# Two-layer attention kernel: score products on 64 rows of the array instead of 128

## The edit

The queries are kept once, in both halves' partitions of one tile, without zeros, as the keys are; all four chunks of 512 queries have a place of their own. A first score product contracts 48 partitions, a second one 50 (48 and the two with the maxima), starting at partition 0 or 64. In a max unit the two halves take turns, so that neighbouring products lie in different halves; in the second scores the halves alternated before. The zeroing of `qs` on POOL, the reloads of query chunks while layer 0 runs and the waits for a free place go; all four chunks are staged in the front. In `Plan` a score product counts half its PE time, and the order of events is worked out anew with that. Layer 1's softmax attention uses the same functions and tiles.

```diff
 K_RUNS = ((0, True, 3), (0, True, 2), (0, True, 1))
 PRODUCTS = sum(count for _, _, count in Q_RUNS)
 SCORE_ROWS = PRODUCTS * D
+SHIFT_ROWS = 2
 
 STORED, STAGED = 16 * len(Q_RUNS), 16 * 2
 SM_SCALE = float(1.0 / np.sqrt(D))
...
         loads(sp, 0)
 
         for half in range(2):
-            sp.dma_start(ks[64 * half + SCORE_ROWS:64 * half + 64], ones).then_inc(ones_placed, 16)
+            sp.dma_start(ks[64 * half + SCORE_ROWS:64 * half + SCORE_ROWS + SHIFT_ROWS], ones).then_inc(ones_placed, 16)
 
 
         for u in range(U + 1):
...
                 n, y = u // 2, u % 2
                 sp.wait_ge(split, u + 1)
                 write_parts(sp, parts_dram[y, :, :, n * CH:(n + 1) * CH], parts[:, u % PR], K_RUNS if y else Q_RUNS, stored[y])
-            if u == 0:
-
-                sp.wait_ge(rows_set, 1)
-            else:
+            if u > 0:
                 n, y = (u - 1) // 2, (u - 1) % 2
                 columns = slice(n * CH, (n + 1) * CH)
                 sp.wait_ge(stored[y], STORED * (n + 1))
                 if y:
                     stage_parts(sp, rows_of[1], parts_dram[1, :, :, columns], n, k_staged[n])
-                elif n < 2:
+                else:
                     stage_parts(sp, rows_of[0], parts_dram[0, :, :, columns], n, q_staged[n])
         sp.wait_ge(ones_placed, 32)
 
...
         ch.then(pool.memset(c["future"][:], 0.0))
         ch.then(pool.affine_select(out=c["future"][:], in_=c["future"][:], compare_op=ALU.is_ge, fill=MASKED,
                                    base=0, pattern=[[-1, P]], channel_multiplier=1))
-        pool.memset(qs[:].rearrange("p b s a t -> p (b s a t)").bitcast(F32), 0.0).then_inc(rows_set, 1)
-        pool.wait_ge(rows_set, 1)
         pool.memset(values[:, :, :, D:D + 1], 1.0).then_inc(ones_set, 1)
         pool.wait_ge(ones_set, 1)
 
...
                 squared[n] = act + SQUARE_NS
             self.events.append(("network", len(self.ring) - 1))
 
-        def place_free():
-            cq = jobs[first[0][0]][0]
-            return 0 if cq < 2 else moved.get((cq - 1) * NQ - 1, NEVER - STAGE_NS) + STAGE_NS
-
         def unit_ready(at=0):
             return max(at, unit_seen[len(self.units) - 2] if len(self.units) >= 2 else 0)
 
...
             columns = {"turn": P, "norm": 2 * W, "fc": 8 * W, "sums": 4 * T * P}.get(kind, 4 * W)
             if kind == "max":
                 columns = HALVES * what[3] * len(what[0])
-            pe += columns * PE_NS + PASS_NS
+            pe += columns * (PE_NS / 2 if kind == "max" else PE_NS) + PASS_NS
             read = {"max": columns, "turn": P, "norm": W // 2}.get(kind, W)
             dve = max(dve, pe + LAND_NS) + DVE_NS + read * DVE_COLUMN_NS
             unit_seen.append(dve + SEEN_NS)
...
                 k = s // SB
                 n, (t, skip, masked) = groups[k]
                 columns = self.HB * (W - skip)
-                pe = now + columns * PE_NS + PASS_NS
+                pe = now + columns * PE_NS / 2 + PASS_NS
                 act = max(act, product_seen[k - RING] if k >= RING else 0)
                 use_bank(("scores", s, None), columns)
                 scores_seen.append(ring_seen[-1])
...
 
     diagonal = {} if late_rows else {k: i for i, k in enumerate(k for k, (_, g) in enumerate(groups) if g[2])}
 
-    def place(cq):
-
-        return cq % qs.shape[2]
+    def rows(half, shifted):
+
+        return slice(64 * half, 64 * half + SCORE_ROWS + (SHIFT_ROWS if shifted else 0))
 
     def slot(u):
 
...
         def _(sp):
             if before:
                 before["sync"](sp)
-            freed = []
+            if more_loads:
+                more_loads(sp)
             for kind, e in events:
                 if kind == "unit" and units[e][0] == "turn":
 
...
                     sp.wait_ge(unit_used, e + 1)
                     for half in range(2):
                         row = 64 * half + SCORE_ROWS
-                        sp.dma_start(qs[row:row + 2, half, place(cq), 2 * j:2 * j + 2, :].rearrange("o b q -> o (b q)"),
+                        sp.dma_start(qs[row:row + SHIFT_ROWS, cq, 2 * j:2 * j + 2, :].rearrange("o b q -> o (b q)"),
                                      max_rows[half * R:(half + 1) * R, n % 2, :]).then_inc(max_loaded[n % 2], 16)
-
-                    for e in freed:
-                        sp.wait_ge(weighed, plan.last[e] + 1)
-                        more_queries(sp, jobs[e][0] + 2)
-                    freed = []
-                elif kind == "move" and more_queries and jobs[e][1] == NQ - 1 and jobs[e][0] + 2 < NC:
-                    freed = [e]
             for n in range(2):
                 sp.wait_ge(max_loaded[n], MAX_LOADED * len(jobs) // 2)
 
...
                     if kc not in k_here:
                         pe.wait_ge(*k_staged[kc])
                         k_here.add(kc)
-                    for half in range(2):
-                        for m, pr in enumerate(prs):
+                    for m, pr in enumerate(prs):
+                        for half in range(2):
                             ins = pe.matmul(ps[:, bank + half, m * w:(m + 1) * w],
-                                            qs[:, half, place(cq), 2 * j + pr, i * P:(i + 1) * P],
-                                            ks[:, 2 * j + pr, kc * CH:kc * CH + w], start=(m == 0), stop=masked is None,
-                                            skip_group_check=True)
+                                            qs[rows(half, False), cq, 2 * j + pr, i * P:(i + 1) * P],
+                                            ks[rows(half, False), 2 * j + pr, kc * CH:kc * CH + w],
+                                            start=(m == 0), stop=masked is None, skip_group_check=True)
                     if masked is not None:
                         for half in range(2):
                             ins = pe.matmul(ps[:, bank + half, 0:len(prs) * w].rearrange("p (m w) -> p m w", w=w)[:, :, masked:],
...
                     pe.wait_ge(exped, b - SRING + 1)
                 bank = ps[:, bank_of(b), :].rearrange("p (h q) -> p h q", h=HB)
                 for m, pr in enumerate(prs):
-                    ins = pe.matmul(bank[:, m, skip:W], ks[:, 2 * j + pr, t * P:(t + 1) * P],
-                                    qs[:, half, place(cq), 2 * j + pr, skip:W],
+                    ins = pe.matmul(bank[:, m, skip:W], ks[rows(half, True), 2 * j + pr, t * P:(t + 1) * P],
+                                    qs[rows(half, True), cq, 2 * j + pr, skip:W],
                                     start=(m == 0), stop=not (masked and late_rows), skip_group_check=True)
                 if masked and late_rows:
                     ins = pe.matmul(bank[:, :, skip:skip + masked], identb[:], late_rows(HB),
...
         with ExitStack() as ctx0:
             w0 = Core(nc, ctx0)
             wo, bout = w0.sb("wo0", [P, P]), w0.sb("bout", [P, P])
-            qs = w0.sb("qs", [P, 2, 2, H // 2, CH], BF16)
+            qs = w0.sb("qs", [P, NC, H // 2, CH], BF16)
             G = F0 // P
             cols, fcT, projT = w0.sb("cols0", [P, S]), w0.sb("fcT", [P, F0]), w0.sb("projT", [P, G, P])
 
...
                 w0, ps, c, x_chunks, others, weights, qs, ks, rows_in(qs), a["ones"], wqkv, bias, bias_v, bout,
                 w_fc, w_proj, fbT, v, x, xn, cols, hidden, tern, m1, values, parts_dram, q_staged[0], k_staged[0])
 
-            def more_queries(sp, n):
-
-                stage_parts(sp, rows_in(qs)[0], parts_dram[0, :, :, n * CH:(n + 1) * CH], n, q_staged[0][n])
-                for half in range(2):
-                    rows = slice(64 * half + SCORE_ROWS, 64 * half + SCORE_ROWS + 2)
-                    sp.dma_start(qs[rows, half, n % 2], a["zeros"]).then_inc(q_staged[0][n], 16)
-                if n == NC - 1:
-                    sp.dma_start(norms.g1[:], a["g1"].partition_broadcast(P)).then_inc(norms.g1_in, 16)
-                    sp.dma_start(pick[:], a["pick"]).then_inc(first_in, 16)
-                    sp.dma_start(wf[:], a["softmax_weights"].rearrange("p (n d) -> p n d", n=5)).then_inc(first_in, 16)
+            def next_layer_loads(sp):
+                sp.dma_start(norms.g1[:], a["g1"].partition_broadcast(P)).then_inc(norms.g1_in, 16)
+                sp.dma_start(pick[:], a["pick"]).then_inc(first_in, 16)
+                sp.dma_start(wf[:], a["softmax_weights"].rearrange("p (n d) -> p n d", n=5)).then_inc(first_in, 16)
 
             attention(nc, w0, ps, "a0", EVERY, c, qs, ks, values,
                       (lambda i, kc, w: c["future"][:], None),
-                      wo, x, x, [(sem, STAGED + (16 * 2 if n >= 2 else 0)) for n, sem in enumerate(q_staged[0])],
-                      full(k_staged[0]), more_queries, before=front, base_ready=(biased, 1),
+                      wo, x, x, full(q_staged[0]), full(k_staged[0]), next_layer_loads, before=front, base_ready=(biased, 1),
                       network=(cols, fcT, projT, hidden, tern, m1, uT, gate, tern_made), aside=norms.early())
 
 
```

(19 more changed lines are left out.)

## The computation

```python
def _L0_attn_ref(x, Wqkv, bqkv, Wout, bout):        # x: (1, 2048, 128); 16 heads of 8
    qkv = (x @ Wqkv + bqkv).reshape(B, S, 3, H, D)
    q, k, v = (qkv[:, :, 0], qkv[:, :, 1], qkv[:, :, 2])
    scores = jnp.einsum('bthd,bshd->bhts', q, k * softmax_scale)
    scores = scores + causal_mask                    # -10000 above the diagonal
    attention = jax.nn.softmax(scores, axis=-1)
    context = jnp.einsum('bhts,bshd->bthd', attention, v)
    return context.reshape(B, S, E) @ Wout + bout
...
x = x + _L0_attn_ref(xn, ...) + _L0_ffn_ref(xn, ...)     # relu squared, ternary weights
xn = _layernorm(x, axis=-1)
x = x + _L1_attn_ref(xn, ...) + _L1_ffn_ref(xn, ...)     # linear attention; then a block with
                                                         # causal softmax attention and 8 experts
```

## The kernel as it stood

| what | before |
|---|---|
| span of the profile, slowest core | 747.6 us |
| spans of the 8 cores | 735.0 to 747.6 us |
| PE busy | 655.1 us (88%) |
| DVE busy | 521.8 us (70%) |
| ACT busy | 416.9 us (56%) |
| L868 DVE reduction of two banks, 336 of them | 380.2 us busy, mean 1171 ns |
| L803 ACT exponential, 768 | 342.1 us busy, mean 515 ns |
| L757 PE probabilities with values, 1792 | 172.9 us busy |
| granted TensorE clock, mean of the core | 0.95 |

### One profiled run, no edit

One profiled execution on the slowest core, in us unless ns is written; L12 is line 12 of the kernel. 1 busy time (PEld: TensorE's weight loads), 2 busy tenths in 40 slices (PEclk: granted clock), 3 DMA queues, 4 the chain that ended last, 5 costly groups with the idle time before them and its releaser, 6 DMA issues. The chain is left out here.

```text
span 747.6 us, 12072 instructions; the slowest of 8 cores (735.0 to 747.6 us)
## 1 busy us (share of the span) xinstructions
PE 655.1 (88%) x4658; PEld 305.5 (41%) x4658; DVE 521.8 (70%) x809; ACT 416.9 (56%) x925; POOL 120.6 (16%) x146
## 2 busy tenths in 40 slices
PE   2618999999999999999999999998777569999398
PEld 1314545333353333343333333322365315565287
DVE  6857788878888878888787777724087497761154
ACT  2411665667757667676777767777524305547242
POOL 4882222111110100101002010021113200000000
PEclk9967999999999999999999999999879799999589
DMA  6898002000000400000000000000065910000250
GB/s 139 169 266 180 3 1 46 2 1 1 2 2 1 73 0 2 0 1 1 2 1 1 1 1 1 1 2 1 0 188 133 229 18 2 2 1 3 74 184 8
DMA packets 37960, 32.64 MB, mean 44 GB/s; under 512 B 7496, under 2 KB 37080, under 8 KB 37608
## 3 DMA queue, kind: packets, MB, share of 16 engines
q1 hardware_dynamic: 36240, 31.01, 17.5%
q10 hardware_dynamic: 1664, 0.86, 0.5%
HBM read 21.76 MB, written 9.96 MB: 42 GB/s over the span
## 5 line engine op out<-in xcount | busy, mean ns | idle before, releaser
L868 DVE TENSOR_REDUCE a_part_max<-psum 128x2 f32<-128x1024 f32 (+2 forms) x336 | 380.2, 1171 | 83.2 <-PE psum L689 44.1
L803 ACT ACTIVATE a_probs<-psum 128x512 f32<-128x512 f32 (+8 forms) x768 | 342.1, 515 | 172.3 <-PE psum L737 116.1
L737 PE MATMUL psum<-qs,ks 128*128 128x512 bf16 (+3 forms) x640 | 174.1, 350 | 8.7 <-ACT a_probs L803 7.7
L683 PE MATMUL psum<-ks,qs 128*128 128x512 bf16 (+3 forms) x640 | 164.0, 353 | 18.8 <-DVE values L274 16.4
L757 PE MATMUL psum<-a_probs,values 128*9 128x512 f32 (+15 forms) x1792 | 172.9, 460 | 0.7 <-POOL a_probs L835 0.5
L683 PEld LDWEIGHTS psum<-ks,qs 128*128 128x128 bf16 x640 | 52.0, 99 | 125.8 <-issue 55.4
L737 PEld LDWEIGHTS psum<-qs,ks 128*128 128x128 bf16 x640 | 59.4, 99 | 107.3 <-ACT a_probs L803 68.6
L835 POOL TENSOR_SCALAR_AFFINE_SELECT a_probs<-a_probs 128x512 f32<-128x512 f32 x64 | 40.9, 639 | 244.6 <-ACT a_probs L803 244.6
L757 PEld LDWEIGHTS psum<-a_probs,values 128*9 128x9 f32 x1792 | 26.6, 88 | 47.4 <-issue 30.8
L897 DVE RECIPROCAL a_rden<-psum 128x16 f32<-128x16 f32 (+1 forms) x20 | 4.9, 247 | 55.6 <-PE psum L700 55.4
L683 PE MATMUL psum<-ks,qs_own 128*128 128x512 bf16 x96 | 29.7, 392 | 12.3 <-issue 6.3
(11 more groups left out here) (208 smaller groups left out, 569.4 us busy)
## 6 DMA issues: line engine op xcount, KB each, us to landing
ks<-parts SPq DMA_DIRECT2D x16, 384.0 KB, 7.6
parts<-p_parts SPq DMA_DIRECT2D x8, 384.0 KB, 8.1
qs<-parts SPq DMA_DIRECT2D x8, 384.0 KB, 8.2
parts<-p_parts SPq DMA_DIRECT2D x8, 256.0 KB, 8.1
tables<-in_tables SPq DMA_DIRECT2D x1, 2048.0 KB, 9.9
parts<-parts SPq DMA_DIRECT2D x4, 384.0 KB, 4.1
moe_raw<-in_wg SPq DMA_DIRECT2D x8, 192.0 KB, 5.7
moe_raw<-in_wu SPq DMA_DIRECT2D x8, 192.0 KB, 5.8
```

Of the source, the lines that this page charges most:

```text
L683: ins = pe.matmul(ps[:, bank + half, m * w:(m + 1) * w], qs[:, half, place(cq), 2 * j + pr, i * P:(i + 1) * P], ks[:, 2 * j + pr, kc * CH: ...
L737: ins = pe.matmul(bank[:, m, skip:W], ks[:, 2 * j + pr, t * P:(t + 1) * P], qs[:, half, place(cq), 2 * j + pr, skip:W], start=(m == 0), st ...
L803: act.activation(probs[:, k % RING, half, prs[0]:prs[-1] + 1, skip:W], ps[:, bank_of(b), :].rearrange("p (h q) -> p h q", h=HB)[:, :, skip:W],
L868: dve.tensor_reduce(part_max[:, b, :, kc].rearrange("p (h m i) -> p h m i", h=2, m=2)[:, :, prs[0]:prs[-1] + 1, i], ps[:, bank:bank + 2, 0 ...
```

## Expected

The prediction took TensorE as the bound where the change acts, with DVE next. Its terms, 38 + 15 + 9 - 3 = 59 us off 748.7, gave 690 us, range 664 to 724.

## On the chip

Change in run time: +10.9%.

The changed kernel takes 830.76 us (median of 11 runs) against 750.50 us (10 runs): a ratio of 1.1085, interval 1.1037 to 1.1134, slower by 11%. In some runs of either kernel the cores of one die or of both are granted a lower clock and the time is some per cent longer: ratios leave these runs out, and where an experiment has no ratio, the times named are those of its other, undisturbed runs, if it has any. All eight cores became slower, with mean clocks in the profiled run of 0.80 to 0.83 instead of 0.95 to 0.96.

The account below looks back on a forecast made before the run.

Parts of the forecast that it names:

- TensorE is the bound and DVE comes next: Layer 0, 80 to 440 us: TensorE busy for about 119 of 120 us, DVE next at 82% busy.
- Products of the two halves run side by side: Score products: neighbours in different array halves overlap, cutting first scores by about 80 us and second scores by 50 of TensorE.
- DVE reaches 92%: Layer 0 up to 440 us: DVE goes from 82% to 92% busy, so 360 us become about 322.
- 38 us in the main part and 15 at the end of layer 0: Layer 0: 38 us saved up to 440 us, and about 15 from 440 to 540 us, where ACT is next.
- Staging two more query chunks comes out near zero: In the front: staging two more query chunks, against no zeroing and fewer chunks later, costs about nothing net.
- About 9 us go in layer 1: Layer 1, 75 us with TensorE busy for 39.81 of 40 us and DVE 29.77: about 9 us saved.
- A lower clock costs 3 us: In places a less busy TensorE may be granted a lower clock: 3 us lost.
- The named way to a slower kernel: No products overlap, or form changes drain the array: about 250 changes at 0.1 us give 774 us; slower had chance 0.06.

## Afterwards

### Why the prediction was wrong

It forecast 690 us from 749: 38 us less in the main part of layer 0, 15 at its end, 9 in layer 1, and 3 us lost to a lower clock. The kernel took 830.8.

The main cause is layer 1's softmax attention, which went from 75 to 141 us on core 4, the slowest core of the changed kernel's profile. That is 66 of its 85 us of loss. With layer 1's products alone put back to 128 rows the kernel took 763.6 us. Two effects make up these 66 us; how they share them is an estimate, by difference:

- **Changes of form.** In layer 1 a step of the second scores is two products of the same half, then a mask over 128 rows, so nothing overlaps and PE goes from 64 rows to 128 and back. Each such pair of changes cost some 0.2 us (a step took 0.30 us with them and 0.11 without, in the old kernel). In the old kernel with the masks alone cut to 64 rows, this took layer 1 from 75 to 100.6 us, of which at most 4 are a lower clock in the first 20 us; the changed kernel with extra full-array products, at 0.98 of the clock, took 129.5 us, and less 27 for the added columns that is 27 over 75. So the changes cost some 21 to 27 us. The Trainium skill, page TensorEngine Tiling (Array Packing), section Key Properties, says that changing the tiling mode drains TensorE; the trace agrees, at about 0.1 us for one change.
- **Clock.** The other 39 to 45 us come from 1.2 GHz in place of 2.4: the granted clock was 0.50 from 640 to 700 us where it had been 1.00. With 64-row scores and the masks left out it was still 0.63 to 0.75. With 128-row scores and the changes alone it was 1.00 in the middle of the stretch, but 0.50 to 0.63 in its first 10 us, so the changes have a part in it too. Extra full-array products in the changed kernel brought it to 0.98 on one core and to 0.73 to 0.94 on the others. The Trainium skill, page TensorE: Matmul & The Clock Gate, section What's actually happening, says that the clock follows how busy PE has been lately. By the profile's busy share the trace does not agree: PE had a product in flight for 57.5 of 60 us at 1.2 GHz.

Point by point:

- "TensorE is the bound and DVE comes next" was right for layer 0. At full clock DVE rose from 97 to 103 busy us in 120.
- "Products of the two halves run side by side" was right for layer 0: two start every 0.22 us.
- "DVE reaches 92%" was too high: 86% (102.86 of 120). At the full clock, between 200 and 440 us, DVE's waits for the products and their masks fell only from 36.5 to 28.7 us. One reason is that a masked unit gains nothing, its overlap paid back in two changes of form: 0.54 us (220.34 to 220.88, core 4) against 0.55 in the kernel before (237.43 to 237.98, core 6). Before 200 us, at 0.89 of the clock, the waits rose from 14.4 to 26.6 us.
- "38 us in the main part and 15 at the end of layer 0": instead layer 0 ended 13 us later. With the plan's old weights, and layer 1 on 128 rows, the kernel took 734 and 739 us, and layer 0's attention, from its first to its last second-score product, took 437 to 445 us on the eight cores instead of 456 to 458. So the overlap gave 11 to 20 of the forecast 53 us, and the new order took all of it back: with it, and layer 1 on 128 rows, the same stretch took 460 to 471 us. The new order left no feed-forward products for the end, where the clock was then 0.50 to 0.54 on the eight cores, against 0.87 on core 0 with the old weights; that the one caused the other is likely from these rows but was not tested alone.
- "Staging two more query chunks comes out near zero" was right: layer 0's second scores started at 75.2 us after and 74.8 before, on the mean of the eight cores.
- "About 9 us go in layer 1" is the step that failed. The overlap was carried over from layer 0 without asking which half the neighbours in layer 1 use. There a second-score step has two products of one half and then a full-array mask, and the stretch took 66 us more instead of 9 less.
- "A lower clock costs 3 us" is the term that was mis-sized: some 39 to 45 us in layer 1 alone. It was put down to a less busy TensorE, with no row behind its size, and the clock fell where PE stayed busy.
- The named way to a slower kernel had the drain at the right size (0.1 us a change), but took it for an alternative to the overlap. Both came: overlap in layer 0 and in layer 1's max units, lost time at the changes in both layers, and the low clock with them.

### What to carry to other kernels

Products in row tiles paid here only where the next product lay in the other tile and nothing of another form stood between; read the order of the instructions stage by stage before counting a gain, and count two changes of form, 0.1 us each here, for every full-array product in between. Where half-filled products and changes of form followed one another, TensorE ran at half its clock while the profile showed it busy, so read the granted clock beside the busy share. When a plan's cost changes, look at where it moves the work that fills gaps.

### What the runs showed of the hardware that was not expected

- With PE busy for 57.48 of 60 us the granted clock was 0.50; over the whole 137 us of layer 1's second scores on core 0 it was 0.55. Adding 128 full-array products of 512 columns brought it to 0.98 on that core between 640 and 740 us, and to 0.73 to 0.94 on the others, most of which swung between 0.50 and 1.00. On that core the attention with more work took 129.5 us instead of 136.8.
- A step that goes from 64 rows to 128 and back took 0.22 us more than its columns at 2.4 GHz and 0.23 us more at 1.2 GHz: nearly the same time at either clock. A step of one form lost 0.02 to 0.03 us at 2.4 GHz.
- What exactly the clock follows stays open. It was low with half-array score products without the masks (0.63 to 0.75), and also, in the first 10 us of layer 1's second scores, with full-array score products and 64-row masks between them (0.50 to 0.63, where the kernel before had 1.00).
